# Causal attention input: the values' bias by a product of ones, their copy on ScalarE, and waits for stores moved to the loads

## The diff under test

Four things change. (1) The values' product accumulates onto a product of a row of ones (`unit`, 1 x 128) with the bias row repeated four times, and ScalarE copies the sum from PSUM to `S` at the end of its slot; VectorE's sum goes. (2) The buffers `qk_parts` and the semaphores `stored` live on into the next block; the input block no longer waits for its last stores, each load of a stack waits for its own store. (3) In both local attention blocks VectorE's statistics for the first feed-forward normalization come one slot later, behind the maxima of the scores, and ScalarE's half of the normalization one slot later. (4) `OS` shares the memory of a buffer that is free by then.

```diff
--- before.py
+++ after.py
@@ -806,7 +806,7 @@
                         after(act, q["ssq"], i - 1, 2)
                         after(act, q["qkps"], i, 2)
                         act.activation(SQ[:, Q_], QK[:, Q_], ACT.Square).then_inc(q["sq"].sem, 1)
-                    if n == NT + 1:
+                    if n == NT + 2:
                         qf["ln"].apply_act(act, L * NB, lambda t: [HB[:, t, HALF:D]], lambda t: [SHB[0][:, t, :]])\
                           .then_inc(qf["hb"].sem, 1)
 
@@ -828,6 +828,9 @@
                         after(dve, q["ex"], i - 1, 2)
                         after(dve, q["sc"], i)
                         dve.tensor_reduce(mx[:, :], SCH, AX, ALU.max, negate=True).then_inc(q["nmx"].sem, 1)
+                    if n == NT + 1:
+                        dve.wait_ge(qf["shd"][0].sem, L * NB * 16 + 32)
+                        qf["ln"].stats(dve, L * NB, lambda t: [S[:, t, 0:HALF], SHB[0][:, t, :]])
                     if has(n, 1):
                         i, b, t = tile(n - 1)
                         after(dve, q["radd"], i, 1)
@@ -878,9 +881,6 @@
                         after(dve, q["ot"], i - 1)
                         dve.tensor_tensor(ON[:, :, :].rearrange("p (b h) d -> p b h d", b=2), OH[:, :, :, 0:DH],
                                           rech.unsqueeze(3).to_broadcast([P, 2, 4, DH]), ALU.mult).then_inc(q["d3"].sem, 1)
-                    if n == NT:
-                        dve.wait_ge(qf["shd"][0].sem, L * NB * 16 + 32)
-                        qf["ln"].stats(dve, L * NB, lambda t: [S[:, t, 0:HALF], SHB[0][:, t, :]])
                     if n == NT + 1:
                         qf["ln"].shift(dve, L * NB)
                         qf["ln"].apply(dve, L * NB, lambda t: [HB[:, t, 0:HALF]], lambda t: [S[:, t, 0:HALF]])\
@@ -1079,6 +1079,8 @@
         KS = [sb(f"k_stack{u}", [P, H2, SEQ], BF16, ctx=outer) for u in range(2)]
         GH = 8
         loaded = [[steps(f"cat_loaded{u}{g}") for g in range(2)] for u in range(2)]
+        PARTS = [sb(f"qk_parts{u}", [P, 2, 3, SEQ], BF16, ctx=outer) for u in range(2)]
+        stored = [steps(f"cin_stored{u}") for u in range(2)]
         ONES = sb("stack_ones", [3, SEQ], BF16, ctx=outer)
         ones_ok, set_ok = steps("cat_ones"), steps("cat_stacks_set", 2)
         MAXR = 3 * 3 * D2
@@ -1108,13 +1110,14 @@
             Y = sb("attn_in", [P, TB, D], ctx=ctx)
             YT = sb("attn_in_t", [P, SEQ], ctx=ctx)
             Rm = [sb(f"qk_rest{k}", [P, SEQ], ctx=ctx) for k in range(2)]
-            PARTS = [sb(f"qk_parts{u}", [P, 2, 3, SEQ], BF16, ctx=ctx) for u in range(2)]
             st = sb("cin_pieces", [P, TB, 6], ctx=ctx)
             mv = [sb(f"cin_mv{u}", [P, TB, 2], ctx=ctx) for u in range(2)]
             ve = [sb(f"cin_var{u}", [P, TB], ctx=ctx) for u in range(2)]
             neg = [sb(f"cin_neg_mean{u}", [P, TB], ctx=ctx) for u in range(2)]
             rs = [sb(f"cin_rs{u}", [P, TB], ctx=ctx) for u in range(2)]
             sh = [sb(f"cin_sh{u}", [P, TB], ctx=ctx) for u in range(2)]
+            unit = sb("bias_ones", [1, P], ctx=ctx)
+            unit_ok = steps("cin_unit")
             TPp = ps("in_t_ps", [P, SEQ], ctx)
             QP = [ps(f"qk_p{k}", [P, SEQ], ctx) for k in range(2)]
             VPp = ps("v_p", [P, TB, D], ctx)
@@ -1123,7 +1126,6 @@
                 steps("cin_" + n) for n in ("y_ok", "tp", "yt", "vps", "vst", "bs"))
             qk, p1, rest, p3 = (steps("cin_" + n, 2) for n in ("qk", "part1", "rest", "part3"))
             p2 = [steps(f"cin_part2_{n}") for n in "qk"]
-            stored = [steps(f"cin_stored{u}") for u in range(2)]
 
             def items(s):
 
@@ -1149,13 +1151,12 @@
                             g, a = divmod((n - 2) // 2, 3)
                             load_stacks(sp, 0, 0, g, (a,))
                     sp.wait_ge(set_ok.sem, 32)
-                    for u in range(2):
-                        sp.wait_ge(stored[u].sem, 16 * (NB // 2))
 
                 @block.gpsimd
                 def _(pool):
 
                     pool.memset(ONES[:, :].bitcast(F32), TWO_ONES).then_inc(ones_ok.sem, 1)
+                    pool.memset(unit[:, :], 1.0).then_inc(unit_ok.sem, 1)
                     def power(s):
                         u = s % 2
                         if s >= NB:
@@ -1181,6 +1182,7 @@
                 def _(pe):
                     pe.wait_ge(w_in.sem, 64)
                     pe.wait_ge(bs_ok.sem, 1)
+                    pe.wait_ge(unit_ok.sem, 1)
                     for s in SLOTS:
                         b, c = items(s)
                         if c is not None:
@@ -1194,9 +1196,11 @@
                                     .then_inc(qk.sem, 1)
                             if c >= 1:
                                 pe.wait_ge(vst.sem, vst.at(c - 1))
+                            pe.matmul(VPp[:, :, :], unit[:, :], bv[0:1, :].unsqueeze(1).to_broadcast([1, TB, D]),
+                                      start=True, stop=False, skip_group_check=True)
                             for t in range(TB):
                                 last = pe.matmul(VPp[:, t, :], YT[:, t * P:(t + 1) * P], w[:, 2 * D:3 * D],
-                                                 start=True, stop=True)
+                                                 start=False, stop=True, skip_group_check=True)
                             last.then_inc(vps.sem, 1)
                         if b is not None:
                             pe.wait_ge(y_ok.sem, y_ok.at(b))
@@ -1243,6 +1247,10 @@
                             if b >= 1:
                                 act.wait_ge(vps.sem, vps.at(b - 1))
                             act.activation(YT[:, :], TPp[:, :], ACT.Copy).then_inc(yt.sem, 1)
+                        if c is not None:
+                            act.wait_ge(vps.sem, vps.at(c))
+                            act.wait_ge(first.t_ok.sem, first.t_ok.at(c))
+                            act.activation(S[:, c * TB:(c + 1) * TB, :], VPp[:, :, :], ACT.Copy).then_inc(vst.sem, 1)
 
                 @block.vector
                 def _(dve):
@@ -1291,10 +1299,6 @@
                                 dve.scalar_tensor_tensor(Rm[j][:, :], QP[j][:, :], bqs[:, j:j + 1],
                                                          PARTS[c % 2][:, j, 0, :], ALU.add, ALU.subtract)\
                                    .then_inc(rest.sem, 1)
-                            dve.wait_ge(vps.sem, vps.at(c))
-                            dve.tensor_tensor(S[:, c * TB:(c + 1) * TB, :], VPp[:, :, :],
-                                              bv[:, :].unsqueeze(1).to_broadcast([P, TB, D]), ALU.add)\
-                               .then_inc(vst.sem, 1)
                     third(NB - 1)
 
 
@@ -1313,7 +1317,7 @@
             MP = [sb(f"neg_max_parts{g}", [GH * TB, 3, P], BF16, ctx=ctx) for g in range(2)]
             PT = [[sb(f"probs_t{u}_{c}", [P, 1280], ctx=ctx) for c in range(QH)] for u in range(2)]
             VS = [sb(f"values_quad{u}", [P, TB, QH, CW], ctx=ctx) for u in range(2)]
-            OS = sb("o_quad", [P, SEQ], ctx=ctx)
+            OS = first.T[0][:, :, :].rearrange("p t d -> p (t d)")
             rec = sb("crec", [P, TB, QH], ctx=ctx)
             A = ps("scores_a", [P, 3 * 512], ctx)
             B = ps("scores_b", [P, 3 * 512], ctx)
@@ -1364,7 +1368,9 @@
                     def load(b, ub, g):
 
                         sp.wait_ge(sc2.sem, sc2.at((b - 2) * H2 + (g + 1) * GH - 1))
+                        sp.wait_ge(stored[ub].sem, 16 * (b // 2 + 1))
                         load_stacks(sp, b, ub, g)
+                    sp.wait_ge(stored[1].sem, 16)
                     for g in range(2):
                         load_stacks(sp, 1, 1, g)
                     maxima(0, 0, 0)
```

## The computation

```python
x = x + _layernorm(conv(_layernorm(x)))
x = x + _layernorm(local_attention_and_ffn(_layernorm(x)))   # 2 layers
x = x + _layernorm(causal(_layernorm(x)))
x = x + _layernorm(experts(_layernorm(x)))

def causal(x):                       # 16 heads of 8
    q, k, v = split(x @ w_attn + b_attn, 3)
    attn = softmax(where(tril, q @ k.T * scale, -inf))
    return (attn @ v) @ w_proj + b_proj
```

## The kernel as it stood

| what | us |
|---|---|
| time, median of 3 runs | 2541.47 |
| the profiled execution: its own time / its span | 2544.48 / 2542.8 |
| busy in the span: TensorE (PE) / VectorE (DVE) / ScalarE (ACT) / GpSimd (POOL) | 2355.8 / 2077.4 / 1735.4 / 1397.1 |
| granted TensorE clock, mean | 0.961 |
| value products of the causal input stage: first start to last start | 1496.1 to 1571.1 |
| two neighbouring starts of the values' sum (L1295), 0.68 us each | 1523.53, 1528.26 |
| last store of the causal input stage: issue | 1575.79 |
| first product of the causal attention block | 1579.98 |

### Its profile

How to read it: one execution, slowest core, us unless ns; L and a number is a source line. 1 busy time by engine, 2 the same in 40 slices (tenths; PEclk the granted TensorE clock), 3 DMA queues, 4 the chain that set the end, 5 groups by cost and what they waited for, 6 DMA issues and landing times. The chain is left out here.

```text
span 2542.8 us, 61218 instructions
## 1 busy us (share of the span) xinstructions
PE 2355.8 (93%) x21440; PEld 1513.3 (60%) x21440; DVE 2077.4 (82%) x6003; ACT 1735.4 (68%) x4218; POOL 1397.1 (55%) x1516
## 2 busy tenths in 40 slices
PE   5599999999898999999999976999999999699997
PEld 2277777777565777777775643555555554455553
DVE  7688888888566888888886878888888885499997
ACT  6777877877445877877875675466666667366665
POOL 6777777776224777777763542233333334256655
PEclk8799999999899999999999988799999999799999
DMA  4011111111001111111110026122222220000000
GB/s 129 23 31 36 33 34 36 32 35 40 11 17 44 35 32 36 36 31 36 34 37 14 17 73 183 49 69 73 70 70 73 67 72 21 1 14 13 13 13 17
DMA packets 81189, 108.14 MB, mean 43 GB/s; under 512 B 31962, under 2 KB 57462, under 8 KB 76150
## 3 DMA queue, kind: packets, MB, share of 16 engines
q1 hardware_dynamic: 79846, 103.70, 15.6%
q10 hardware_dynamic: 1040, 0.52, 0.1%
HBM read 48.27 MB, written 16.78 MB: 26 GB/s over the span
## 5 line engine op out<-in xcount | busy, mean ns | idle before, releaser
L1522 DVE TENSOR_REDUCE maxima<-scores_a 128x1 f32<-128x512 f32 (+3 forms) x1024 | 429.9, 481 | 77.3 <-PE scores_a L1420 77.2
L1402 POOL TENSOR_SCALAR_AFFINE_SELECT probs_t<-probs_t 128x384 f32<-128x384 f32 (+1 forms) x512 | 196.5, 408 | 372.7 <-ACT probs_t L1504 372.7
L623 POOL TENSOR_TENSOR rnorm<-sumsq,mhalf 128x16 f32<-128x16 f32 x128 | 372.7, 2912 | 45.8 <-DVE sumsq L868 44.6
L1502 ACT ACTIVATE probs_t<-scores_b 128x1024 f32<-128x1024 f32 x256 | 262.2, 1024 | 169.1 <-PE scores_b L1468 169.1
L619 POOL TENSOR_TENSOR rot_a<-rot_a,rot_b 128x512 f32<-128x512 f32 x128 | 163.5, 1278 | 239.8 <-DVE rot_b L858 239.8
L1418 PE MATMUL scores_a<-k_stack,q_stack 72*128 72x512 bf16 (+3 forms) x1024 | 243.6, 314 | 9.3 <-PEq L1134 8.6
L615 POOL TENSOR_TENSOR rot_a<-rot_a,rot_b 128x512 f32<-128x512 f32 x128 | 216.3, 1690 | 0.0
L776 ACT ACTIVATE o_t<-o_ps 128x512 f32<-128x512 f32 x128 | 76.4, 597 | 189.6 <-PE o_ps L690 189.6
L1420 PE MATMUL scores_a<-mk 128*128 128x128 bf16 x1024 | 196.8, 227 | 0.0
L1468 PE MATMUL scores_b<-q_stack,k_stack 75*128 75x512 bf16 (+3 forms) x1024 | 186.4, 305 | 4.7 <-ACT probs_t L1502 4.4
L1433 PE MATMUL o_t_quad<-probs_t,values_quad 128*32 128x512 f32 (+3 forms) x2048 | 178.1, 443 | 2.6 <-POOL probs_t L1402 2.6
(11 more groups left out here) (214 smaller groups left out, 6660.8 us busy)
## 6 DMA issues: line engine op xcount, KB each, us to landing
vx<-v SPq DMA_DIRECT2D x256, 130.0 KB, 2.3
q_stack<-qk_split SPq DMA_DIRECT2D x96, 192.0 KB
k_stack<-qk_split SPq DMA_DIRECT2D x96, 192.0 KB
qk_split<-qk_parts SPq DMA_DIRECT2D x16, 768.0 KB, 4.1
out_dram<-out SPq DMA_DIRECT2D x16, 256.0 KB, 2.3
s_shifted<-S SPq DMA_DIRECT2D x32, 127.0 KB
wq<-in_L_ffn_wqkv SPq DMA_DIRECT2D x2, 768.0 KB, 5.5
q_stack<-neg_max_parts SPq DMA_DIRECT2D x96, 8.0 KB, 1.8
```

The source lines that it names most:

```text
L623: pool.tensor_tensor(rn[:, :], ss[:, :], mhalf[:, :], ALU.pow).then_inc(q["rn"].sem, 1)
L1402: pool.affine_select(diag, diag, [[0, n_], [1, P]], ALU.is_ge, 0.0, base=0, channel_multiplier=-1).then_inc(cut.sem, 1)
L1502: act.activation(PT[u][c][:, 0:1024], B[:, 0:1024], ACT.Exp).then_inc(ex.sem, 1)
L1522: last = dve.tensor_reduce(MX[g][:, hh % GH, i:i + 1], A[:, OFF[i]:OFF[i] + (i + 1) * P], AX, ALU.max)
```

## Timing with the edit

Change in run time: -0.33%.

| what | us |
|---|---|
| after, median of 8 runs | 2531.16 (2527.18 to 2535.65) |
| before, median of 8 runs on the same chip | 2539.60 (2536.43 to 2542.23) |
| ratio, 95% interval | 0.9967 (0.9957 to 0.9977), 8.4 us less |
| the profiled execution after: its own time / its span | 2532.43 / 2530.7 |

The time fell as forecast, but not where it was forecast. These lines of the page after show busy time, share of the span and instructions of the engines, and TensorE's granted clock in 40 slices of the span.

A forecast was written before the change was run, and what follows sets the result against it. VectorE was taken to set the input stage's 4.72 us period, with TensorE's loop (4.84 us with the product) taking over; -2 - 3.9 - 3.5 = -9.4 us gave about 2532 us, range 2526 to 2538.5.

The forecast's parts named there:

- Local attention's last slots: Last slots of both local attention stages: ScalarE's normalization a slot later, statistics behind the maxima, 3.5 us less for two layers.
- the copy that comes earlier: Last slots of local attention: the transposes' copy comes about 1.7 us earlier once exponentials no longer wait behind the normalization.
- The slots of the input stage: Causal input stage: period grows some 0.12 us (1.8 us over 15 slots), about 4 us of store waits go; net -2 us.
- the loop through TensorE: Causal input stage: copy, products, transposes and handover take 3.98 us; with the product of ones 4.84 us.
- VectorE's freed time: Causal input stage: removing the sum takes about 0.6 us from VectorE's 4.72 us period, yet the period does not shrink.
- The added product: Causal input stage, TensorE: the product of ones, 512 fp32 columns like one of L1193, adds about 0.86 us.
- ScalarE's queue: Causal input stage: ScalarE's own chain, with the values' copy of about 0.55 us, comes to about 4.8 us.
- the waits for stores: Causal input stage: parts ready about 1 us earlier, so about 4 of ScalarE's 6.1 us of store waits go.
- The end of the input stage: Block boundary after the causal input stage: moving the wait for the last store to the loads returns 3.9 us.
- The way to the other side: Input stage: period 5.6 us, 15 slots lose 13 us, about 2547 us; chance of slower by over 0.3%: 0.04.

## Afterwards

### Why the prediction was right in its total and wrong in its terms

The forecast was 9.4 us less, in three terms: 2 us from the slots of the causal input stage, 3.9 from the end of that stage, 3.5 from the last slots of the two local attentions. Measured were 8.4 us less (ratio 0.9967, interval 0.9957 to 0.9977). In the traces the last slots of local attention gave back 10.7 us and the input stage with its end cost 5.8. Two terms missed by much and in opposite directions: that the total came out near is luck.

**The main cause of the gain** is the place of ScalarE's half of the first feed-forward normalization in the last slots of local attention. It stood ahead of exponentials whose maxima were ready, and waited 4.05 us for VectorE's shift (the term of the normalization that is added), which comes late. With this half alone one slot later, the kernel took 2526.43 us against 2537.92 (ratio 0.9954); with VectorE's statistics moved as well, 2524.19 against 2541.30 (0.9930); with the statistics alone, 2537.73 against 2537.92 (1.0001). Once ScalarE's half is moved the statistics do count in the traces: with that half alone moved the two blocks' last slots took 14.8 and 17.3 us, with both 14.2 and 14.2; whether the times differ by it the intervals (0.9941 to 0.9967 and 0.9912 to 0.9948) leave open. In the traces the last slots shrank from 19.8 to 14.3 us and from 19.4 to 14.2.

**Local attention's last slots, forecast 3.5 us less, in the trace 10.7 less.** The mechanism was right and the size was not. The forecast counted 1.7 us a block for the copy that comes earlier; the first block's steps show 2.2 us from the order of the work. Left out was TensorE's clock: before, behind 1.39 us of idle time, its granted clock in these slots fell to 0.50 (1.2 GHz of 2.4) at 639.3 us and stayed there for some 10 us, and the same value products with what surrounds them took 2.96 us in place of 1.79. The clock's part is 2.9 to 3.3 us of the first block's 5.5. By the Trainium skill, page "TensorE: Matmul & The Clock Gate", section "What's actually happening", a monitor sets this clock by how busy TensorE has lately been, at one of two levels, and activity lifts the lower one. The traces agree on the levels, 1.00 and 0.50, and on these slots: after the change TensorE was busy 3.33 us of 4 there (639 to 643 us), and the clock stayed at 1.00. They do not show a busy TensorE lifting it in every case: at the start of the input stage it was busy 3.31 to 4.00 us of each 4 after the change, and the clock stayed at 0.50 for 18 us.

**The slots of the input stage, forecast -2 us, measured +9.1 without the stage's end.** That the product would lengthen the loop through TensorE was right, and so was it that VectorE's freed time would shorten nothing. Three sizes were not:
- The added product was put at 0.86 us, like a query product. From its start to the next it takes 1.05, and its neighbours grow too (1.82 to 1.91 and 0.89 to 1.00 us), while the weight loads at the change between a one-row and a full product wait longer (9.2 us of such waits before, 27.2 after). The loop came to 5.25 us, not 4.84. With the copy on ScalarE but no product the period was 4.83 us, set by ScalarE's queue, which the forecast had at 4.8. From the third slot on the 13 slots up to the last took 68.2 us against 65.2, which is 6.8 us more by the period (5.5 of them the product's) and 3.8 less, as the waits for stores are gone.
- At the stage's start the first transposes come behind 5.9 us of idle time, and the clock is at 0.50. Before, it is at 1.00 again after the first slot. With the product it stays at 0.50 for two slots of 9.33 us: 18.65 us in place of 10.67, the largest single loss (8.0 us). The forecast took all durations at the full clock.
- The waits for stores vanished wholly (6.1 us), not by 4. They gave 5.7 us: 3.8 in the 13 slots and 1.9 in the last. So 8.0 + 6.8 - 5.7 make the 9.1 us.

With the bias and copy alone the kernel took 2549.62 us against 2541.30 (ratio 1.0024). In the whole change this took back part of what the normalization's place had won.

**The end of the input stage, forecast -3.9 us, measured -3.3.** The next block's first product starts 0.9 us after the last split in place of 4.2; a barrier's own time was left out. With only the waits for stores moved the kernel took 2536.06 us against 2541.30 (0.9976).

**The way to the other side** that the forecast named, a period of 5.6 us, did not come; the period reached 5.25 us, and the stage lost more in its first two slots, at half the clock, than by the period in the 13 behind them (8.0 us against 6.8).

Not settled: why the clock returns later with the product in the stage's first slots, although TensorE was as busy or busier (3.94, 4.00, 3.31 and 4.00 us of 4 in four stretches of 4 us at half the clock) than before the change (3.35 of 4). No run took that apart: none put another product in the place of the one-row product. Nor is the medians' difference accounted for stretch by stretch: the local attention and input terms of the pair of traces add up to 4.9 us less, the medians to 8.4, and the part with the normalization alone also gained more (17 us) than its last slots show (10.7). The traces' unchanged stretches scatter by 1.5 to 4 us. Nor do the parts add up: the ratios of the normalization alone (0.9930), the bias and copy alone (1.0024) and the waits for stores alone (0.9976) make 0.9930 together, the whole change measured 0.9967, and the gap of 0.37% is a little more than the four intervals combined (about 0.3%). A part may be the clock elsewhere in the kernel: over 29 runs of the kernel before on one chip the time went from 2531.75 us, with a mean granted clock of 0.968, to 2547.59, with 0.961, and the runs with the normalization alone had 0.968 to 0.972. That is not shown.

### What to carry to other kernels

Work for the next block that is tucked into the last slots of a pipeline belongs behind everything in its queue that the drain still waits for: a wait at the head of an in-order queue delays ready work, and the idle time it makes on TensorE is paid twice, since what follows may run at half the clock. When a term of VectorE's is moved to TensorE, price the whole loop that a slot closes, with the weight loads that no longer hide, and look at the stretches where TensorE runs at its lower clock, where the added product costs double (2.00 us to the next start in place of 1.05). And a total that comes out right says little: cut both traces at the same instructions and check each term.

### What the runs showed of the hardware

- A product of one row against 512 columns in fp32 took as much of TensorE's time as a full one or more: 1.05 us to the next start, against 0.91 for a 128-row product with as many columns (half of 1.82). The table in section "Why this matters for your kernels" of the same page of the Trainium skill says that a single matmul over 32 rows takes as long as one over 128. The trace agrees for one row, and the 1.05 us hold a weight load that does not overlap the products (0.76 us of idle time before it, 0.24 before).
- GpSimd's copy of a 128x512 part to bf16 took 0.61 us before (1.08 in one of 16) and 1.00 to 1.14 after, when it ran beside VectorE's subtraction (L1262); VectorE's next subtraction waited 0.50 us for it in every slot. It was not on the path.
- The same idle time did not always bring the clock down: behind 1.38 us of idle before the same transposes it fell in the kernel before (1.39 us) and stayed at 1.00 in the first block of the kernel with only ScalarE's half moved; in that kernel's second block it fell, behind 1.73 us.
- At the start of the input stage TensorE's return from 0.50 to 1.00 came late with the added product, though TensorE was no less busy: with a one-row product in each slot of the input stage it took 18 us from the first query product in two traces of two, in the six without that product 3.4 to 5.2 us.
